# Weights of the first tile fetched in pieces in order of use, output weights split during the second tile

## The edit

The weights of step 0 come in six pieces of 512 columns in the order Wk, first two quarters of Wq, Wv, last two quarters of Wq, with the biases in four transfers between and behind them. The projections of step 0 run in that order, each waits for its own piece only, and their splits stand between them in VectorE's list, which also makes two of the high parts. The rows of tile 2 (the second tile) are asked for ahead of the last bias transfer and the constants, and Wo after them. Wo is split as four pieces at four places of step 1, and the output projection of each group of heads waits for its own piece. The gate rows are turned later in step 0. In the feed-forward pass the gathered expert rows count up one semaphore for each group of four tiles (two for the last) where there was one for each two tiles.

```diff
+        half = KC * BANK
+        stage = es.enter_context(nc.sbuf_tensor("stage", [P, QF], F32))
+        raw_fc = kept["raw_fc"][:, :, :, :].rearrange("p r f c -> p (r f c)")
+        slots = [stage[:, 0:half], stage[:, half:], raw_fc[:, 0:half], raw_fc[:, half:], qk[:, half:QF]]
...
+        FIRST_ORDER = (0, 1, 2, 5, 3, 4)
...
+        pieces = [own_columns(ins["Wk"], 0, wkv_h, wkv_l), weight_piece(ins["Wq"], 0, wq_h, wq_l),
+                  weight_piece(ins["Wq"], BANK, wq_h, wq_l), own_columns(ins["Wv"], KVF, wkv_h, wkv_l),
+                  weight_piece(ins["Wq"], 2 * BANK, wq_h, wq_l), weight_piece(ins["Wq"], 3 * BANK, wq_h, wq_l)]
+        WO_FIRST = len(pieces)
+        for g in range(NKV):
+            heads = slice(g * GQ, (g + 1) * GQ)
+            pieces.append((wo_h[:, heads, :], wo_l[:, heads, :], wo_rows[:, heads, :]))
+        slot_of = (0, 1, 2, 0, 3, 4, 1, 2, 3, 0)
+        DVE_HIGHS = (3, 4)
...
             def load_piece(n):
-                s = stage_of[n]
-                earlier = [m for m in range(n) if stage_of[m] == s]
-                if earlier:
-                    sp.wait_ge(raw_l, earlier[-1] + 1)
-                for part, src in pieces[n][3]:
-                    sp.dma_start(part(stage[s]), src).then_inc(raw_in[s], 16)
+                if fills_before(n):
+                    last = max(m for m in range(n) if slot_of[m] == slot_of[n])
+                    sp.wait_ge(raw_l, last + 1)
+                sp.dma_start(staged(n), pieces[n][2]).then_inc(raw_in[slot_of[n]], 16)
+
+            def load_bias(i, b, col):
+                n = b.shape[0]
+                sp.dma_start(bias[:, col:col + n], b.partition_broadcast(P)).then_inc(bias_in[i], 16)
 
             load_tile(0, 0, 0)
-            for n in range(WO_FIRST):
+            load_piece(0)
+            load_bias(0, ins["bk"], QF)
+            load_piece(1)
+            load_bias(1, ins["bq"][0:2 * BANK], 0)
+            load_piece(2)
+            for n in range(3, WO_FIRST):
                 load_piece(n)
+            load_bias(2, ins["bv"], QF + KVF)
             load_tile(0, 1, 1)
-            at_col = 0
-            for b in (ins["bq"], ins["bk"], ins["bv"]):
-                n = b.shape[0]
-                sp.dma_start(bias[:, at_col:at_col + n], b.partition_broadcast(P)).then_inc(bias_in, 16)
-                at_col += n
+            load_bias(3, ins["bq"][2 * BANK:QF], 2 * BANK)
...
+                if isinstance(t, int) and t == 0:
+                    for n in range(WO_FIRST, len(pieces)):
+                        load_piece(n)
...
             reciprocal_std(0)
-            reciprocal_std(1)
...
+                        if j == 1 and isinstance(t, int) and t == 0:
+                            reciprocal_std(1)
...
             split_high(0)
             x_highs(0)
-            for n in range(1, WO_FIRST):
-                split_high(n)
+            split_high(1)
+            split_high(2)
 
             def step(k, p, t):
+                first, second = (isinstance(t, int) and t == n for n in (0, 1))
...
+                if second:
+                    split_high(WO_FIRST)
                 if has(t, -1):
                     exponents(t - 1, 1)
                 if has(t, 0):
                     squares(t, 1)
+                if first:
+                    split_high(piece_of(4))
+                if second:
+                    split_high(WO_FIRST + 1)
...
+                if second:
+                    split_high(WO_FIRST + 2)
...
+                if first:
+                    x_highs(1)
+                if second:
+                    split_high(WO_FIRST + 3)
...
+            def split_high(n):
+                dve.wait_ge(raw_in[slot_of[n]], (fills_before(n) + 1) * 16)
+                dve.tensor_copy(pieces[n][0], staged(n)).then_inc(raw_h_dve, 1)
...
-                split_low(n)
-            x_statistics(0, 1, 1)
-            dve.wait_ge(bias_in, 48)
-            dve.wait_ge(raw_l, WO_FIRST)
+            split_low(1)
...
+            def first_projections():
+
+                add_bias(0, 0)
+                split_low(2)
+                split_high(3)
+                add_bias(0, 1)
+                split_low(3)
+                split_high(4)
+                add_bias(0, 2)
+                split_low(4)
+                x_statistics(0, 1, 1)
+                add_bias(0, 5)
+                split_low(5)
+                dve.wait_ge(raw_l, WO_FIRST)
+                add_bias(0, 3)
+                x_normalise(0, 1, 1)
+                add_bias(0, 4)
+                norm_weights()
+                x_lows(1)
...
+                if second:
+                    split_low(WO_FIRST)
+                if has(t, 0) and not first:
                     add_bias(t, 2)
                 if has(t, -1):
                     sums(t - 1, 1)
-                if has(t, 0):
+                if second:
+                    split_low(WO_FIRST + 1)
...
+                    if second:
+                        split_low(WO_FIRST + 2 + u)
...
-                if isinstance(t, int) and t == 0:
-                    for n in range(WO_FIRST, len(pieces)):
-                        split_low(n)
...
                 if isinstance(t, int) and t == 0:
-                    pe.wait_ge(raw_l, 1 if j in (0, 5) else WO_FIRST)
+                    pe.wait_ge(raw_l, piece_of(j) + 1)
...
-                for j in range(6):
+                first, second = (isinstance(t, int) and t == n for n in (0, 1))
+                for j in FIRST_ORDER if first else range(6):
...
-                    if isinstance(t, int) and t == 1:
-                        pe.wait_ge(raw_l, len(pieces))
+                    if second:
                         pe.wait_ge(gate_split, 1)
                 for g in range(NKV):
+                    if second:
+                        pe.wait_ge(raw_l, WO_FIRST + g + 1)
...
-                                                ).then_inc(y_in[t // 2], 16)
+                                                ).then_inc(y_in[NG if n == BEFORE - 1 and t >= (n + 1) * GT - 2 else n], 16)
...
-                for i in tiles:
-                    dve.wait_ge(y_in[n * 2 + i // 2], 4 * 16)
+                dve.wait_ge(y_in[n], (GT if n == BEFORE - 1 else 2 * GT) * 16)
+                if n == BEFORE - 1 and GT - 1 in tiles:
+                    dve.wait_ge(y_in[NG], GT * 16)
```

More of the change, by code:

```diff
@@ L140, in attention_pass @@
         consts_in = sem("consts_in")
-        bias_in = sem("bias_in")
-        raw_in = [sem(f"raw_in{i}") for i in range(3)]
-        raw_h = sem("raw_h")
+        bias_in = [sem(f"bias_in{i}") for i in range(4)]
+        raw_in = [sem(f"raw_in{i}") for i in range(5)]
+        raw_h, raw_h_dve = sem("raw_h"), sem("raw_h_dve")
         raw_l = sem("raw_l")
@@ L174, in attention_pass @@
         raw_fc_in, cleared, x1_out, x2_out = kept["raw_fc_in"], kept["cleared"], kept["x1_out"], kept["x2_out"]
[L177 to L181, removed]
@@ L182, in attention_pass @@
-        H2 = NH // 2
+        half = KC * BANK
+        stage = es.enter_context(nc.sbuf_tensor("stage", [P, QF], F32))
+        raw_fc = kept["raw_fc"][:, :, :, :].rearrange("p r f c -> p (r f c)")
+        slots = [stage[:, 0:half], stage[:, half:], raw_fc[:, 0:half], raw_fc[:, half:], qk[:, half:QF]]
         ACT_NORM = 3
         bank_of = (4, 0, 1, 2, 3, 4)
[L186 to L196, removed]
@@ L198, in attention_pass, with weight_piece @@
-        stage_of = [2, 0, 1, 2, 1]
-        raw_count = [[], [], []]
-        for n, piece in enumerate(pieces):
-            s = stage_of[n]
[L202 to L205, removed]
+        FIRST_ORDER = (0, 1, 2, 5, 3, 4)
+        def weight_piece(w, col, h, l):
+            rows = w.rearrange("(k p) n -> p k n", p=P)
+            return (h[:, :, col:col + BANK], l[:, :, col:col + BANK], rows[:, :, col % QF:col % QF + BANK])
@@ new lines, in own_columns @@
+        def own_columns(w, col, h, l):
+            rows = w.rearrange("(k p) n -> p k n", p=P)
+            return h[:, :, col:col + BANK], l[:, :, col:col + BANK], rows
+        wo_rows = ins["Wo"].rearrange("(h p) n -> p h n", p=P)
+        pieces = [own_columns(ins["Wk"], 0, wkv_h, wkv_l), weight_piece(ins["Wq"], 0, wq_h, wq_l),
+                  weight_piece(ins["Wq"], BANK, wq_h, wq_l), own_columns(ins["Wv"], KVF, wkv_h, wkv_l),
+                  weight_piece(ins["Wq"], 2 * BANK, wq_h, wq_l), weight_piece(ins["Wq"], 3 * BANK, wq_h, wq_l)]
@@ new lines, in attention_pass, with fills_before, act_highs, piece_of @@
+        WO_FIRST = len(pieces)
[4 more added lines that the diff above has]
+        DVE_HIGHS = (3, 4)
+        def fills_before(n):
+            return slot_of[:n].count(slot_of[n])
+        def act_highs(n):
+            return sum(m not in DVE_HIGHS for m in range(n))
+        def piece_of(j):
+            return FIRST_ORDER.index(j)
@@ L207, in at, with staged, nth @@
+        def staged(n):
+            like = pieces[n][2]
```

(95 more changed lines are left out.)

## The computation

```python
# attention; x is layer-normalised, ctx is not; weights in float32
q = (layernorm(x) @ Wq + bq)                 # 256 x 2048
k = (ctx @ Wk + bk); v = (ctx @ Wv + bv)     # 256 x 512 each
q, k = rmsnorm(q, qn_w), rmsnorm(k, kn_w)
probs = softmax(q @ k.T / sqrt(128) + mask)
x = x + tanh(g_xattn) * ((probs @ v) @ Wo)   # Wo: 2048 x 256
# feed-forward
y = shared_ffn(layernorm(x)) + sum over top-2 experts
x = x + tanh(g_ffn) * y
```

## Where the time went without the edit

| | |
|---|---|
| median of 3 runs | 1130.74 us (1130.63 to 1130.84) |
| the profiled execution's own time, and its span | 1132.29 us, 1130.5 us |
| TensorE matmul busy (share of the span) | 1082.4 us (96%) |
| VectorE, ScalarE, GpSimd busy | 829.3, 681.0, 683.8 us |
| TensorE busy in 0:60, in 60:100 us | 38.7 us, 40.0 us |
| mean granted TensorE clock, 30:36 us and 48:52 us | 0.50 to 0.53, 0.50 |

### One profiled run, no edit

One profiled execution on the slowest core, in us unless ns is written; L12 is line 12 of the kernel. 1 busy time (PEld: TensorE's weight loads), 2 busy tenths in 40 slices (PEclk: granted clock), 3 DMA queues, 4 the chain that ended last, 5 costly groups with the idle time before them and its releaser, 6 DMA issues. The chain is left out here.

```text
span 1130.5 us, 27443 instructions
## 1 busy us (share of the span) xinstructions
PE 1082.4 (96%) x8498; PEld 957.9 (85%) x8499; DVE 829.3 (73%) x1718; ACT 681.0 (60%) x2324; POOL 683.8 (60%) x881
## 2 busy tenths in 40 slices
PE   4799999999999999999999999869999999999997
PEld 3698889888888888888888889757877899998886
DVE  5778887888888788878888887746545655663667
ACT  5676776677677767766776777623344455554322
POOL 3577777778778777777787787730777000002775
PEclk9799999999999999999999999968999999999999
DMA  8011121112112111211121122035687444445664
GB/s 287 33 60 49 45 82 43 48 52 72 45 46 65 59 48 43 81 43 48 53 71 47 43 69 75 25 109 180 209 262 244 122 131 130 130 136 174 211 209 147
DMA packets 103136, 113.72 MB, mean 101 GB/s; under 512 B 10153, under 2 KB 90418, under 8 KB 102706
## 3 DMA queue, kind: packets, MB, share of 16 engines
q1 hardware_dynamic: 89650, 87.89, 24.8%
q0 software_dynamic: 6144, 16.79, 4.5%
q10 hardware_dynamic: 7296, 8.46, 2.5%
HBM read 62.76 MB, written 50.33 MB: 100 GB/s over the span
## 5 line engine op out<-in xcount | busy, mean ns | idle before, releaser
L394 ACT ACTIVATE sq_junk<-qk 128x128 bf16<-128x128 f32 x640 | 188.9, 298 | 57.0 <-DVE qk L536 56.8
L1207 POOL DMA_INDIRECT ex_all<-sorted_y,slot x64 | 66.9, 1045 | 177.3 <-DMA sorted_y<-raw_p 158.1
L338 POOL TENSOR_TENSOR rnorm<-meansq,neg_half 128x4 f32<-128x4 f32 x160 | 161.5, 1010 | 12.6
L62 PE MATMUL yb<-wo_h,ot_h 128*128 128x256 f32 x512 | 154.8, 302 | 0.0
L64 PE MATMUL yb<-wo_h,ot_l 128*128 128x256 f32 x512 | 144.2, 282 | 0.0
L63 PE MATMUL yb<-wo_l,ot_h 128*128 128x256 f32 x512 | 144.0, 281 | 0.0
L343 POOL TENSOR_TENSOR qk<-qk,rnorm 128x512 f32<-128x512 f32 x128 | 133.2, 1040 | 10.0
L523 DVE TENSOR_TENSOR qt_l<-turn,qt_h 128x512 f16<-128x512 f32 x128 | 85.6, 689 | 63.6 <-ACT qt_h L484 63.4
L394 ACT ACTIVATION_READ_ACCUMULATOR sq_junk<-qk 128x1 f32 x640 | 121.1, 189 | 0.0
L320 POOL TENSOR_TENSOR probs<-probs,row_max 128x512 f32<-128x512 f32 x64 | 68.9, 1077 | 86.2 <-DVE row_max L560 86.2
L536 DVE TENSOR_TENSOR qk<-work,bias 128x512 f32<-128x512 f32 x160 | 106.0, 679 | 17.6 <-PE work L64 17.6
(11 more groups left out here) (217 smaller groups left out, 3450.3 us busy)
## 6 DMA issues: line engine op xcount, KB each, us to landing
sorted_x<-zeros SPq DMA_DIRECT2D x32, 288.0 KB, 2.8
raw_p<-sorted_x SPq DMA_DIRECT2D x36, 256.0 KB, 2.8
sorted_y<-raw_p SPq DMA_DIRECT2D x36, 256.0 KB, 2.2
xt<-in_x_dram SPq DMA_DIRECT2D x32, 128.0 KB, 2.2
ct<-in_ctx_dram SPq DMA_DIRECT2D x32, 128.0 KB, 2.2
xr<-in_x_dram SPq DMA_DIRECT2D x32, 128.0 KB, 2.0
x_scratch<-x SPq DMA_DIRECT2D x32, 128.0 KB, 1.7
x_scratch<-xn SPq DMA_DIRECT2D x32, 128.0 KB, 1.8
```

Source lines behind the costliest of these rows:

```text
L62: eng.matmul(out, stat_hi, mov_hi, start=first, stop=False)
L338: pool.tensor_tensor(rnorm[:, s], meansq[:, s], neg_half[:, s], ALU.pow).then_inc(rn_ready, 1)
L394: ins_ = act.activation(sq_junk[:, col:col + HD], qk[:, col:col + HD], ACT.Square, scale=1.0 / QK_GAIN, accum_out=sumsq[:, 4 * j + h:4 * j ...
L1207: pool.indirect_dma_start(picked[:, t, s, :], None, sorted_y, bass.IndirectOffsetOnAxis(ap=slot[:, s, t:t + 1], axis=0)).then_inc(y_in[t / ...
```

## On the chip

New time over old: 0.9976, so close to no change.

The changed kernel takes 1128.3 us (median of 20 runs, 1126.31 to 1132.59), the kernel before, in runs beside it, 1131.44 us: a ratio of 0.9976, 95% interval 0.9969 to 0.9984, so some 3 us faster, where 6.5 were forecast. The profiled execution took 1127.39 us, its span is 1125.7 us. It is a favourable pair: the spans differ by 4.8 us, the medians by 3.1.

A forecast was written before the change was run, and what follows sets the result against it. Where the change acts, only latency was taken to bound the time. 4 us from earlier turns of Q plus 2.5 us net from the probabilities wait gave 6.5 us: 1130.7 - 6.5 = 1124.2 us, range 1121.8 to 1127.4.

The forecast's parts named there:

- the sum: Gain forecast at the first output product: 4 us from earlier turns of Q plus 2.5 us net in step 1, 6.5 us.
- The first projection 3.6 us earlier: Start of step 0: with copy and subtraction halved and the piece landing sooner, K's projection starts near 9 us, not 12.52.
- The turns of Q (the transposes that step 0 ends with) 4 us earlier: End of step 0: turns restart near 26.5 us instead of 30.49, so step 1 starts near 34 us instead of 37.90.
- the low part of x behind the weights of the norms: Step 0: TensorE waits 3.68 us on x's low part, behind the norms' weights and a late transfer, before Q's turns.
- The wait for the probabilities, 2.5 us net: Step 1: TensorE's 3.35 us wait goes with Wo split in four; the last two splits cost a microsecond or so.
- The kernel ends earlier by what the first output product gains: From the first output product at 56.39 us TensorE is full for the rest of attention; that product's gain reaches the end.
- The strongest way to be slower: Step 1: four Wo splits, 4.6 us on VectorE, cost more than the earlier start gives, 1133 us; chance of slower 0.03.
- The semaphores of the gathered expert rows: Feed-forward pass: they cost nothing as long as the rows land before their use, which they do.

## Afterwards

### Why the prediction was right in its direction and wrong in its size

The forecast was 1124.2 us, 6.5 us less than before, in a range of 1121.8 to 1127.4. The time measured is 1128.3 us, a ratio of 0.9976 (0.9969 to 0.9984), faster as forecast but outside the range, and by about half of the sum.

**The main cause of the gain is the front**: the first tile's weights in six pieces in the order of their use, each projection waiting for its own. With that alone, and the output weights split in one block at the end of the first tile's step (step 0), the kernel takes 1128.43 us, ratio 0.9976, the same as with the whole change. With the output weights split in step 1 alone the ratio is 0.9999 (0.9990 to 1.0008): that half gives nothing that can be measured.

**The first projection 3.6 us earlier: right.** It moved from 12.52 to 8.84 us, 3.7 earlier, by halving a copy (1.91 to 1.06 us) and a subtraction (2.29 to 1.23 us), and by a piece that lands earlier.

**The turns of Q (the transposes that step 0 ends with) 4 us earlier: mis-sized, 2.9 (30.49 to 27.58 us).** Step 1, the second tile's, then started 2.8 us earlier, not 4. VectorE's list of splits and biases keeps TensorE waiting 0.5 to 1.45 us before each of five projections in step 0. That the list paces them is shown: with the two high parts that VectorE makes given back to ScalarE, the last projection started 1.1 to 1.3 us earlier and step 1 0.5 to 0.7 us earlier. What holds the turns is what was named in the forecast, the low part of x behind the weights of the norms; that block stands behind the last bias, at 24.5 us, and the projections ended at 24.3 us where the forecast had 23. The mis-sized term is that end.

**The wait for the probabilities, 2.5 us net: this step failed.** The forecast was that with the output weights split in four places of step 1, and not in one block ahead of its first bias, this wait of TensorE goes and only a microsecond or so comes back. The wait did go from 3.35 us to 0.5, but it did not go out of the kernel. TensorE now waits 0.5, 0.2, 1.15 and 0.5 us in four places of step 1, 2.4 us in all, against one wait of 3.1 us in the kernel with the front alone and the block. Three things in the traces make it so. The normalised rows of the next tile, for which TensorE waits 1.15 us, stand behind the third split of 1.21 us. The low parts of the attention's output stand behind the last split: in the changed kernel they land just when TensorE has finished its turns at the low clock (51.6 us), and with the clock held at 1.00 by extra products TensorE waits 0.78 us for them. And GpSimd's normalisation of the probabilities, for which TensorE waits 0.5 us, takes 2.14 and 2.03 us, where it takes 1.04 us with no split beside it: it starts with, or just behind, a split of 1.23 us on VectorE whose two inputs lie in SBUF, and ends 0.9 us after that split. The Trainium skill, SBUF — State Buffer, "SBUF: two separate sides", says that the ports which the two engines share are an exclusive lock that whoever starts first holds for its whole instruction; this trace agrees: 2.03 and 2.14 us are about the split's 1.23 and the 1.04 us one after the other.

In place of 2.5 us the traces show 0.1 to 0.6, and the times none. From the start of step 1 to that of step 2 (the third tile's) it was 26.23 us with the four places and 26.33 with the block, both with the new front, 27.04 and 27.62 with the old one. With TensorE's idle time filled by products that nobody reads, so that the granted clock was 1.00 through step 1, it was 26.12 us with the four places and 26.28 us with the block.

**"The kernel ends earlier by what the first output product gains": failed too.** That product gained 4.8 us and the start of step 2 4.2 us. TensorE was full between them in both kernels, but the second stretch of halved clock (granted 0.50) lay at 47 to 54 us before, ahead of that product and partly over idle time, and lies at 49.5 to 53 us after, reaching 1.4 us into the rows of products behind it, for which TensorE needs 9.70 us in place of 9.13. With the output weights' place changed alone the product gained 2.3 us, step 2 1.3 and the time nothing.

**Was it the clock, then?** For the most part no. With the idle time filled, so that the granted clock no longer fell, step 2 started only 0.9 us earlier than in the better trace of the changed kernel (59.96 against 60.90 us), and the ratio stayed at 0.9968 (0.9956 to 0.9980). With the block and the idle time filled the kernel took 1127.26 us, ratio 0.9957 (0.9944 to 0.9970), against 1128.43 us and 0.9976 (0.9966 to 0.9986) with the block alone. These intervals just overlap, so a microsecond from the clock is neither shown nor excluded. In the traces in which the second low stretch lasted 3.5 us step 1 took 26.0 to 26.3 us, in those in which it lasted 7 us 27.0 to 27.6 us, the kernel before among them. So up to about 1 us of the 4.2 us in the traces may be the length of that stretch, and this length did not go with the kernel in any way that I can name. That would also bring the traces (4.2 us at step 2) nearer to the medians (3.1 us); with one trace of the kernel before it is argued, not shown. A second trace with the old front points to scatter at the start as well: the kernel with only the output weights' place changed, whose time is that of the kernel before, started step 1 at 37.15 us and step 2 at 64.19. Against it the changed kernel gains 2.1 to 2.3 us at step 1 and 2.9 to 3.3 at step 2, near the 3.1 of the medians.

**The strongest way to be slower** (the splits in step 1, 4.6 us on VectorE, cost more than the earlier start gives) is half true: within what the runs resolve they cost what they save, and no more.

**The semaphores of the gathered expert rows** (one for four tiles instead of two) cost nothing, as forecast: from the first gather to the end it is 95.1 us before and 95.2 after.

### What to carry to other kernels

A fill phase is shortened by pieces in the order of use with a wait for each, and this is worth about what the first full step gains at its start, here 2.1 to 2.8 us in the traces, beside 3.1 us in the medians. Work that was moved from one block into four places of an engine with a serial list brought no gain that the times show, as work that TensorE waits for stood behind or beside them: compare the sum of all waits in the stretch, not the one wait that goes. Take as the milestone the start of the next identical step, behind the last stretch of low clock, and not the first instruction after the wait; and ask medians for gains of a microsecond, as the eight traces scatter by 2 us from there to the end (1064.4 to 1066.3 us).

### What the runs showed of the hardware

In the first 60 us the granted clock fell to 0.50 (1.2 GHz) twice, and with 68 small products put into TensorE's idle time it stayed at 1.00 (2.4 GHz) in both places. The Trainium skill, TensorE: Matmul & The Clock Gate, "Part 1: The HAM clock gate", says that the gate follows how busy the array has lately been; the two filled kernels agree. The price of the low clock was smaller than the busy time in it suggests: TensorE was busy for 9.2 us of two such stretches in the changed kernel, and without them step 2 came 0.9 to 1.4 us earlier.

VectorE's plain copy of 1024 float32 columns in SBUF took 0.69 us, less than the subtraction of the same size (1.23 us) and than ScalarE's copy (1.06 us), but 1.53 us while GpSimd was at work on a product of its own that had begun 0.4 us before it. That product took 1.39 us in place of 1.04, but not for the copy's sake: it had begun beside the end of a subtraction of two inputs (15.96 to 17.18 us), and the next one, beside such a subtraction and no copy, took 1.40. In the changed kernel's VectorE timeline these are the two copies:

```profile
14.75 0.69 DVE L531 CAST wkv_h<-stage 128x1024 fp32r<-128x1024 f32 x1
...
17.09 1.53 DVE L531 CAST wq_h<-raw_fc 128x1024 fp32r<-128x1024 f32 x1
```

and in its GpSimd timeline the normalisations, of Q beside the second copy and of the probabilities beside Wo's first two splits (40.21 and 42.85 us on VectorE):

```profile
16.68 1.39 POOL L366 TENSOR_TENSOR qk<-qk,rnorm 128x512 f32<-128x512 f32 x1
...
40.21 2.14 POOL L350 TENSOR_TENSOR probs<-probs,row_inv 128x512 f32<-128x512 f32 x1 [2.29 <-DVE row_inv L586]
42.95 2.03 POOL L350 TENSOR_TENSOR probs<-probs,row_inv 128x512 f32<-128x512 f32 x1 [0.60 <-DVE row_inv L586]
```
